# Local attention: q and k projected with tokens on the partitions, normalised per head from 128x8 sums

### Which function is being tuned?

```python
def _layer(x, wqkv, qs, ksc, wo, lg, lb, w1, b1, w2, b2):
    h = shift_token(x)                       # second half of the features from the token before
    q, k, v = split(h @ wqkv)                # 8 heads of 64
    q = l2norm(q) * qs                       # t / norm over the 64 features of a head
    k = l2norm(k) * ksc
    q = q * cos * scale + rotate_half(q) * sin * scale
    k = k * cos / scale + rotate_half(k) * sin / scale
    # each window of 128 queries sees its own 128 keys and the 128 before them
    sim = where(mask, -max, 8.0 * q @ k.T)
    o = softmax(sim) @ v
    x = x + o @ wo
    h = layernorm(shift_token(x)) * lg + lb
    a, g = split(h @ w1 + b1)
    return x + (a * gelu(g)) @ w2 + b2
```

### What does the change do?

In `window_stage` the shifted tokens become the stationary operand, read straight from `YL`, and q, k and v are each two products of 128x512 with tokens on the partitions, in banks of their own. DVE multiplies q and k by the rotation tables (which `mixing_stage` has multiplied by the per-feature scales, on POOL) and sums the squares per head; POOL adds the two parts. The inverse norms are Ln and Exp of 128x8 numbers, separately for k and q. k is scaled by its own; that of q enters as the `scale` of the softmax's Exp. q and k are then transposed on TensorE and copied to `kt` (DVE) and `qt` (ACT). The mask is added by DVE together with the maxima, one operation per head (128x256), which writes the masked scores to SBUF. Half of the weights' normalisation goes to POOL. The halo window's k and v move into the prologue. The functions for q that mirror those for k are left out below, as are small helpers.

```diff
@@ window_stage @@
+def window_stage(nc, g, d, tag, layer, halo, ahead=()):
     with ExitStack() as ctx:
         s = Scope(nc, ctx, tag)
+        NA, KW, RN = OWN // WIN, 2 * WIN, 2
         ...
+        sqq, sqk, t1q, t2q, t1k, t2k, xq, xk = (s.sb(n, [P, HID]) for n in "sqq sqk t1q t2q t1k t2k xq xk".split())
         ...
+        rq = s.sb("rq", [P, 2, HEADS])
         ...
+        sc = s.sb("sc", [P, 2, 2, MH, KW])
         ...
+        p_t, p_s = ([s.ps(f"{n}{e}") for e in range(2)] for n in ("p_t", "p_s"))
+        p_w = p_v
         ...
         with nc.Block() as block:
             @block.sync
             @block.gpsimd
             def _(pool):
+                if not halo:
+                    pool.memset(kt[:, :, 1, :], 0.0).then_inc(s_ini, 1)
+                    pool.memset(v[:, 2, :], 0.0).then_inc(s_ini, 1)
+                    pool.wait_ge(s_ini, 2)
+                def keys(b):
+                    pool.wait_ge(s_rdk, kb(b) + 1)
+                    pool.tensor_tensor(t1k[:, :], t1k[:, :], t2k[:, :], ALU.add).then_inc(s_ak, 1)
+                    pool.wait_ge(s_ak, kb(b) + 1)
+                    pool.wait_ge(s_rnk, kb(b) + 1)
+                    pool.wait_ge(s_tk, kb(b))
+                    pool.tensor_tensor(heads(xk[:, :]), heads(t1k[:, :]), per_head(rk[:, :]), ALU.mult).then_inc(s_nrk, 1)
+                def queries(b):
+                    pool.wait_ge(s_rdq, b + 1)
+                    pool.wait_ge(s_tq, b)
+                    pool.tensor_tensor(xq[:, :], t1q[:, :], t2q[:, :], ALU.add).then_inc(s_aq, 1)
+                def normalise(a, r):
+                    pool.wait_ge(s_rc, upto(a, NJ, 2 * r + 2))
+                    pool.tensor_tensor(pr[:, r, 1, :, :], pr[:, r, 1, :, :],
+                                       sm[:, r, 1, :].rearrange("p (m o) -> p m o", o=1).to_broadcast([P, MH, KW]),
+                                       ALU.mult).then_inc(s_prp, 1)
+                if halo:
+                    keys(-1)
+                queries(0)
+                keys(0)
+                for a in range(NA):
+                    n, more = a + 1, a + 1 < NA
+                    normalise(a, 0)
+                    if more:
+                        keys(n)
+                    normalise(a, 1)
+                    if more:
+                        queries(n)
             @block.tensor
             def _(pe):
+                def project(p_x, w_x, b, sem):
                     for k in range(DK):
+                        ins = pe.matmul(p_x[:, :], tokens(b, k), w_x[:, k, :], start=(k == 0), stop=(k == DK - 1))
+                    ins.then_inc(sem, 1)
+                def project_k(b):
+                    pe.wait_ge(s_rdk, kb(b))
+                    project(p_k, wk, b, s_pk)
                 ...
+                def turn_keys(b):
+                    pe.wait_ge(s_nrk, kb(b) + 1)
+                    pe.wait_ge(s_ke, kb(b))
+                    if b > 0:
+                        pe.wait_ge(s_ta, upto(b - 1, RN, 1))
+                    turn(p_t[1], xk, s_tk)
+                def turn_queries(b):
+                    pe.wait_ge(s_aq, b + 1)
+                    pe.wait_ge(s_ke, kb(b) + 1)
+                    turn(p_t[1], xq, s_tq)
+                def turn_weights(a, j):
+                    r, e = j // 2, j % 2
+                    pe.wait_ge((s_prd, s_prp)[e], upto(a, RN, r + 1))
+                    if j == 0:
+                        pe.wait_ge(s_ta, upto(a, RN, 0))
+                    elif j == 1:
+                        pe.wait_ge(s_qe, a + 1)
+                    else:
+                        pe.wait_ge(s_td, upto(a, RN, j - 1))
+                    turn(p_t[j == 1], pr[:, r, e, :, :].rearrange("p m n -> p (m n)"), s_tp)
+                def scores(a, r):
                     if r == 0:
+                        pe.wait_ge(s_qe, a + 1)
+                        pe.wait_ge(s_ke, kb(a) + 1)
+                        if not halo:
+                            pe.wait_ge(s_ini, 2)
+                    pe.wait_ge(s_mx, max(0, upto(a, NJ, 2 * r)))
                     for mi in range(MH):
                         m = r * MH + mi
                         for e in range(2):
                             own = slice(64 * e, 64 * e + 64)
+                            ins = pe.matmul(p_s[e][:, mi * KW:(mi + 1) * KW], qt[own, m, :], kt[own, m, :, :], start=True, stop=True,
+                                            tile_position=(64 * e, 0))
                             if mi == MH - 1:
                                 ins.then_inc(s_sc, 1)
                 ...
+                if halo:
+                    project_k(-1)
+                    project_v(-1)
+                project_q(0)
+                project_k(0)
+                if halo:
+                    turn_keys(-1)
+                project_v(0)
+                turn_keys(0)
+                turn_queries(0)
+                scores(0, 0)
+                for a in range(NA):
+                    n, more = a + 1, a + 1 < NA
+                    if more:
+                        project_k(n)
+                    scores(a, 1)
                     if more:
                         project_q(n)
+                    turn_weights(a, 0)
+                    turn_weights(a, 1)
                     if more:
                         project_v(n)
+                    values(a, 0)
+                    turn_weights(a, 2)
+                    if more:
+                        turn_keys(n)
+                    turn_weights(a, 3)
+                    values(a, 1)
+                    if more:
+                        turn_queries(n)
+                    output(a, more)
                     if more:
                         scores(n, 0)
             @block.scalar
             def _(act):
                 act.preload_act_table_set(EXP)
+                def square_k(b):
+                    act.wait_ge(s_pk, kb(b) + 1)
+                    act.wait_ge(s_ssk, kb(b))
+                    act.activation(sqk[:, :], p_k[:, :], ACT.Square).then_inc(s_sk, 1)
                 ...
+                def root_k(b):
+                    act.wait_ge(s_nk, kb(b) + 1)
+                    act.wait_ge(s_nrk, kb(b))
+                    act.activation(lk[:, :], nk[:, :], ACT.Ln, scale=float(2 ** LN_SHIFT)).then_inc(s_lk, 1)
+                    act.wait_ge(s_lk, kb(b) + 1)
+                    act.activation(rk[:, :], lk[:, :], ACT.Exp, scale=-0.5, bias=g["bias"][:, 1:2]).then_inc(s_rnk, 1)
                 ...
+                def query_copy(b):
+                    act.wait_ge(s_tq, b + 1)
+                    act.wait_ge(s_sc, NJ * b)
+                    act.activation(qt[:, :, :].rearrange("p m n -> p (m n)"), p_t[1][:, :], ACT.Copy).then_inc(s_qe, 1)
+                def exps(a, r, e):
                     j = 2 * r + e
+                    act.wait_ge(s_mx, upto(a, NJ, j + 1))
+                    act.wait_ge(s_tp, max(0, upto(a - 1, NJ, j + 1)))
                     for mi in range(MH):
+                        h = 2 * (r * MH + mi) + e
+                        act.activation(pr[:, r, e, mi, :], sc[:, r, e, mi, :], ACT.Exp, bias=nm[:, r, e, mi:mi + 1],
+                                       scale=rq[:, a % 2, h:h + 1], accum_out=sm[:, r, e, mi:mi + 1]).then_inc(s_ex, 1)
                 ...
+                if halo:
+                    square_k(-1)
+                    value_copy(-1)
+                square_q(0)
+                if halo:
+                    root_k(-1)
+                square_k(0)
+                root_q(0)
+                root_k(0)
+                value_copy(0)
+                query_copy(0)
+                for a in range(NA):
+                    n, more = a + 1, a + 1 < NA
+                    exps(a, 0, 0)
+                    exps(a, 0, 1)
+                    if more:
+                        square_k(n)
+                    exps(a, 1, 0)
+                    exps(a, 1, 1)
+                    turned(a, 1)
+                    if more:
+                        root_k(n)
+                        square_q(n)
                         value_copy(n)
+                    turned(a, 3)
+                    if more:
+                        root_q(n)
+                    act.wait_ge(s_o, upto(a, NJ, NJ))
+                    act.wait_ge(s_wo, a)
+                    act.activation(os_[:, :, :].rearrange("p m n -> p (m n)"), p_o[:, :], ACT.Copy).then_inc(s_oe, 1)
+                    if more:
+                        query_copy(n)
             @block.vector
             def _(dve):
+                def rotated(b, p_x, t1, t2, at, sem):
+                    x, to = heads(p_x[:, :]), heads(t2[:, :])
+                    dve.tensor_tensor(heads(t1[:, :]), x, turn_table(b, at).to_broadcast([P, HEADS, DH]), ALU.mult)
+                    half = DH // 2
+                    dve.tensor_tensor(to[:, :, 0:half], x[:, :, half:], turn_table(b, at + 1)[:, :, 0:half].to_broadcast([P, HEADS, half]), ALU.mult)
```

(132 more changed lines are left out.)

276 lines of the change are left out of this document (64 added, 212 removed).

### What did one profiled run look like?

One profiled execution on the slowest core, in us unless ns is written; L12 is line 12 of the kernel. 1 busy time (PEld: TensorE's weight loads), 2 busy tenths in 40 slices (PEclk: granted clock), 3 DMA queues, 4 the chain that ended last, 5 costly groups with the idle time before them and its releaser, 6 DMA issues. The chain is left out here.

```text
span 1008.6 us, 12258 instructions; the slowest of 8 cores (965.6 to 1008.6 us)
## 1 busy us (share of the span) xinstructions
PE 819.2 (81%) x4376; PEld 504.1 (50%) x4376; DVE 455.8 (45%) x1019; ACT 395.8 (39%) x844; POOL 98.8 (10%) x113
## 2 busy tenths in 40 slices
PE   4797389999976899878977383889977978999697
PEld 2383134443323777755545131556645655665464
DVE  1537556774223445653075534266642214455122
ACT  2320044446643333421232343566733325555231
POOL 0005000000000000000000000343300023222000
PEclk9965578889997899876999887899997877888787
DMA  7358900000030000001000070500000000000000
GB/s 217 105 146 149 248 12 3 1 2 3 1 126 1 1 1 1 1 2 42 1 1 1 24 227 4 174 2 1 1 1 1 0 1 1 1 1 1 1 1 26
DMA packets 29515, 38.55 MB, mean 38 GB/s; under 512 B 5080, under 2 KB 20056, under 8 KB 29328
## 3 DMA queue, kind: packets, MB, share of 16 engines
q1 hardware_dynamic: 29456, 37.78, 14.0%
HBM read 31.75 MB, written 5.92 MB: 37 GB/s over the span
## 5 line engine op out<-in xcount | busy, mean ns | idle before, releaser
L774 ACT ACTIVATE ca_pt<-ca_p_s 128x512 f32<-128x512 f32 (+3 forms) x192 | 79.7, 494 | 112.9 <-PE ca_p_s L686 94.7
L790 DVE TENSOR_REDUCE ca_mp<-ca_p 128x1 f32<-128x512 f32 (+3 forms) x152 | 80.5, 558 | 44.3 <-PE ca_p L664 22.0
L664 PE MATMUL ca_p<-ca_ks,ca_qs 96*128 96x512 bf16 (+3 forms) x152 | 56.5, 393 | 20.2 <-issue 14.2
L683 PE MATMUL ca_p_s<-ca_qs,ca_ks 99*128 99x512 bf16 (+3 forms) x192 | 55.8, 362 | 2.3 <-DMA ca_qs<-ca_mt 2.1
L1547 ACT ACTIVATE lo_pr<-lo_p_s,lo_nm 128x256 f32<-128x256 f32 x80 | 36.9, 473 | 35.8 <-DVE lo_nm L1615 35.8
L664 PEld LDWEIGHTS ca_p<-ca_ks,ca_qs 96*128 96x128 bf16 x152 | 15.7, 107 | 62.8 <-issue 32.6
L695 PE MATMUL ca_p_o<-ca_pt,ca_vg 128*32 128x512 f32 (+3 forms) x384 | 44.8, 542 | 0.7 <-DVE ca_osb L813 0.7
L1615 DVE TENSOR_REDUCE lo_nm<-lo_p_s 128x2 f32<-128x512 f32 x40 | 25.8, 686 | 33.6 <-PE lo_p_s L1430 33.5
L2171 DVE SCALAR_TENSOR_TENSOR ml_hh<-ml_p_a,g_ml_vec,ml_ge 128x320 f32<-128x320 f32 x24 | 13.2, 551 | 59.0 <-ACT ml_ge L2138 59.0
L1386 PE MATMUL lo_p_q<-lo_gx,g_lo_wq 128*128 128x128 f32 x176 | 27.2, 319 | 15.2 <-POOL lo_gx L1362 15.2
L2138 ACT ACTIVATE ml_ge<-ml_p_g,g_ml_vec 128x320 f32<-128x320 f32 x24 | 12.7, 527 | 64.4 <-PE ml_p_g L2102 64.4
(11 more groups left out here) (329 smaller groups left out, 1755.2 us busy)
## 6 DMA issues: line engine op xcount, KB each, us to landing
part_dram<-sp_part SPq DMA_DIRECT2D x12, 256.0 KB, 3.0
g_ml_w<-in_mlp_w_dram SPq DMA_DIRECT2D x2, 1536.0 KB, 14.2
ca_qs<-part_dram SPq DMA_DIRECT2D x18, 128.0 KB, 9.5
ca_ks<-part_dram SPq DMA_DIRECT2D x18, 128.0 KB, 10.0
v_dram<-sp_v SPq DMA_DIRECT2D x2, 1024.0 KB, 5.3
g_wmod<-in_wmod_dram SPq DMA_DIRECT2D x1, 1536.0 KB, 11.5
ca_vg<-v_dram SPq DMA_DIRECT2D x3, 512.0 KB, 12.7
g_tab<-in_tab_dram SPq DMA_DIRECT2D x1, 1536.0 KB, 12.1
```

What stands on the lines that cost most here:

```text
L664: ins = pe.matmul(bank[:, 0:c1 - c0], qs[r][0:R0, j, t * P:(t + 1) * P], ks[r][0:R0, j, c0:c1], start=True, stop=not diag)
L683: ins = pe.matmul(p_s[j][:, c0:512], ks[u][0:R0 + 3, j, kt * P:(kt + 1) * P], qs[u][0:R0 + 3, j, n * 512 + c0:(n + 1) * 512], start=True, ...
L774: act.activation(pt[:, st % 2, j, c0:512], p_s[j][:, c0:512], ACT.Exp).then_inc(s_ex, 1)
L790: dve.tensor_reduce(mp[:, t, c, j:j + 1], bank[:, 0:c1 - c0], AX_X, ALU.max).then_inc(s_mx[n % 2], 1)
```

### How long did it take before?

| what | value |
|---|---|
| time, median of 3 runs | 982.37 us (981.03 to 1015.57) |
| profiled execution | one of the three times 982.37, 981.03 and 1015.57 us (which, the page does not say); span of its slowest core 1008.6 us (cores 965.6 to 1008.6) |
| PE busy | 819.2 us (81%), 4376 matmuls |
| PEld busy | 504.1 us (50%) |
| DVE busy | 455.8 us (45%) |
| ACT busy | 395.8 us (39%) |
| POOL busy | 98.8 us (10%) |
| first matmul of layer 0's attention | at 629.5 us |
| last addition to `Z` of layer 1's attention | at 940.7 us |

### What was expected?

TensorE bounds attention before, a chain across engines after: four windows a layer, some 5.5 us longer each, less savings, make layers about 7 and 16 us longer, about +20 with clock gains. Forecast 1002 us, 8 in 10 between 972 and 1024.

### Faster or slower?

Change in run time: +6.9%.

The kernel after takes 1045.47 us (median of 4 runs, 1042.08 to 1055.39), the kernel before on the same chip 981.7 us (median of 4 runs, 978.8 to 1015.57; without the longest 981.03): 1.069 times as long, 95% interval 1.0636 to 1.0744. That is +64 us where +20 was forecast. That ratio, and the kernel times of the experiments, leave out runs in which the cores of one die showed a lower clock than the others; on the chip of the first four experiments that leaves none of the kernel before and one or two of each other kernel, so these are read by the length of a window in their traces.

The account below looks back on a forecast made before the run.

Parts of the forecast that it names:

- the side: Whole kernel: slower by over 2%, chance 0.50, against 0.35 for within 2% and 0.15 for faster by over 2%.
- TensorE bounds the kernel before where the change acts; afterwards a chain does: Local attention windows: TensorE falls from 19.0 us a window to 13 to 14; a chain across engines then sets the pace.
- Two more table loads a window, all four in the chain: ScalarE, every window: four table loads of 1.28 us instead of two, for separate roots of k and q, all in the chain.
- The output product ahead of the scores lengthens the window: Window's end: copies and output product, now ahead of the next scores, take the chain from 22.3 to 25 us.
- About 25 us a window: Full attention windows: the chain from the start of one window's scores, added through every engine, comes to about 25 us.
- 5.5 us more a window, from 19.0 and 19.9 us before: Four windows a layer: each some 5.5 us longer than the 19.0 us of layer 0 and 19.9 of layer 1.
- The last window about 17 us: Last window of each layer, without a successor: takes about 17 us.
- The halo window in the prologue gives about 10 us back: Layer 0: the halo window moved into the prologue gives about 10 us back.
- The memsets and token copies that go give a little: Attention layers: the memsets and token copies that go give a little time back, with no number.
- A less loaded TensorE gets a few us back through its clock: Elsewhere in the kernel: a less loaded TensorE may be granted a few us.
- the sums of 7 and 16: Attention layers: layer 0 comes out about 7 us longer and layer 1 about 16 us.

Follow-up runs that it names:

- the first four experiments: On the kernel after: one table set, 1002.73 us; q's square earlier, 1039.74; next scores earlier, 1038.94 and 1039.77. On the kernel before: one table set, 990.75 us.

### Why was the prediction right on the side and wrong on the size?

The main cause, shown: the change made a window of the local attention layers wait on a chain that crosses all engines, with four table loads of 1.28 us on ScalarE and the output product in it. A window took 27.4 us instead of 19.06. With the table set that holds both Ln and Exp, and with that line changed alone, it took 20.6 us at best (at a mean clock of 0.92) and 21.5 to 23.4 otherwise. With that, the next scores ahead of the output product, and q's square ahead of k's root, the kernel took 980.52 us against 980.44 of the kernel before and 1045.47 of the kernel after. Fewer TensorE operations bought next to nothing in between: at full clock TensorE's 18.4 us a window became 15.0 in that last kernel, and the window was only 0.2 us shorter; most of its windows ran at a lower clock and took 20.1 us or more.

Step by step:

- *TensorE bounds the kernel before where the change acts; afterwards a chain does.* Right, though the chain lay close behind: when the roots of q and k were taken apart in the kernel before, which puts 3.1 us more a window on ScalarE, a window grew by 2.4 us at full clock. TensorE was busy for 18.4 of 19.0 us of a window before; without the sums and rotations it was put at 13 to 14 us, and took 15.0 at full clock. After, it was busy for 57.3 of 82.4 us of three windows, though its work there ran at a mean clock of 0.81.
- *Two more table loads a window, all four in the chain.* Right, and more costly than their own time: taking out 5.1 us of loads gave 6.8 us where a window took 20.6. Putting two more loads a window into the kernel before, by taking the roots of q and k apart and nothing else, cost 31 us (ratio 1.031), of which the split's longer Lns and Exps are a small part. Taking its two out gave 0.14 us a window. The Trainium skill, "ScalarE: Activation LUTs", section "Table sets: the hidden batching unit", names the set that holds both functions; by its rule the loads are avoidable, and the trace of the kernel with that set shows none in the window.
- *The output product ahead of the scores lengthens the window.* Right: changing the order back, loads kept, took 3.35 us off most windows.
- *About 25 us a window.* This is the step that failed most: the term was mis-sized, and measured 27.4 us. From the start of the scores the chain was put at 11, 14, 17.8, 19.3, 22.3 and 25 us after the Exps and a copy, k's root, VectorE's copy, the last transposes' copy, q's root and the output product; in the trace these ended at 11.0, 14.1, 18.1, 20.0, 23.1 and 27.4 us. Most of the miss is in the last step: copies and output product were put at 2.7 us and took 4.3. The product took 3.79 us of it, where it had taken 2.05 at full clock in the kernel before, because TensorE, which had been idle for much of the time before it, ran it at a granted clock of 0.50. The last transposes took 1.09 us for the same reason, where four others in the window took 0.66 at a higher clock. A VectorE operation on 128x8 numbers took 0.92 us and one on 128x2 numbers 0.65, instead of 0.17 and 0.16, each beside a GpSimd operation.
- *5.5 us more a window, from 19.0 and 19.9 us before.* Wrong at its base as well. The 19.9 us for layer 1 was a mean over four intervals, the last of which is the short last window (13.7 us), on a core whose clock was low there (21.9 us for the others). At full clock both layers stood at 19.06 us, so the difference is 8.4 us.
- *The last window about 17 us.* It took 20.1 us, 5.3 and 6.6 us more than before.
- *The halo window in the prologue gives about 10 us back.* This failed: the saving was counted, and the table loads at the head of the layer were not. From layer 0's first matmul to its first addition the kernel before took 51.9 us and the kernel after 51.6. The work ahead of the loop has three roots there, with six table loads, and the first window behind it is itself some 8 us longer. With the one table set it took 41.3 us, and the kernel before with that set still 52.1: the 10 us were there, and the loads ate them.
- *The memsets and token copies that go give a little.* No number was given, but four windows at 5.5 us make 22 us a layer, and the sums of 7 and 16 leave this term 5 to 6 us a layer. In layer 1 the way to the first addition grew from 39.5 to 43.8 us with a window 8.4 us longer in it, so about 4 us came back (an estimate, and it does not tell this term from others).
- *A less loaded TensorE gets a few us back through its clock.* In the attention layers the other way round: the granted clock fell from 0.95 to 0.78. Outside them a little came back: on core 1 the stretch between the layers took 55.3 instead of 58.0 us (clock 0.90 and 0.91) and the one behind them 60.1 instead of 61.6 (0.90 and 0.86).

Together: the two layers grew by 30.3 and 36.0 us on the same core, where 7 and 16 were summed. Of these 66 us the six full windows are 50.5, the two last windows 12, and the ways to the first additions 4. The side was right by the mechanism that was named; the size failed on the length of a window and on the 10 us from the halo window.

### What carries over to other kernels?

Before moving work off the engine that bounds a loop, add up the path from one iteration's first step to the next one's, through every engine in its program order; it becomes the bound the moment the full engine is relieved. In this case two table loads a window could be had for 0.14 us while another engine was full and the path had slack, and cost their whole length or more once the path set the pace: keep Ln and Exp in one set, and issue the next iteration's first step ahead of this one's last. Take a loop's length from single intervals at one clock, not from a mean that holds the last iteration.

### What did the runs show of the hardware?

In the kernel after, TensorE ran at half its clock after it had waited, so a wait cost twice. Stretches of the kernel after (TensorE's busy time first after the length, the granted clock third from the end): the output product, the first part of the next window, the waits of its middle, and the value products:

```profile
740.70:744.40 3.70, 3.68 (x16) 3.49 (x16) 0.00 (x0) 0.46 (x1) 0.00 (x0) 0.50 0.02 4
744.40:755.50 11.10, 8.90 (x37) 4.49 (x37) 8.90 (x33) 5.90 (x19) 2.31 (x2) 0.98 0.00 1
757.30:762.60 5.30, 0.66 (x4) 0.42 (x4) 3.49 (x7) 2.21 (x4) 3.26 (x3) 0.93 0.00 0
762.60:768.10 5.50, 4.11 (x24) 3.04 (x24) 0.57 (x1) 4.20 (x7) 0.00 (x0) 0.50 0.00 0
```

After 5.3 us in which TensorE worked for 0.66, the clock fell to 0.50 (1.2 of 2.4 GHz), and rose again only behind the output product. With the loads gone the same product ran at 1.00 and took 2.05 instead of 3.79 us. The Trainium skill, "TensorE: Matmul & The Clock Gate", section "HAM oscillation — how this bites in real kernels", describes this kind of return to the low clock after idle gaps; the trace agrees.

VectorE's tiny operations on SBUF ended with the GpSimd operation beside them. One of 128x8 numbers began at 761.06 us and took 0.92 us, GpSimd's addition of two 128x512 tiles in SBUF lay from 760.69 to 761.95; the scaling of the maxima took 0.65 us beside another such addition and 0.16 us elsewhere, while VectorE's reads of PSUM beside them kept their length (0.42 us). The Trainium skill, "GPSIMD Engine Reference", section "1. Specifications", says that the SBUF interfaces are shared between the two engines, with contention when VectorE reads in a two-port mode or has two SBUF inputs. That fits the scaling, which reads two tiles in SBUF; the one of 128x8 numbers reads one, so by this it would have to run in a two-port mode, which the trace does not show. No run isolates either.

The softmax's Exp of 128x256 numbers took 588 ns instead of 473 with a per-partition scale as well as a bias, and its input in SBUF instead of PSUM. The Trainium skill, "ScalarE: Activation LUTs", section "What ACT_TABLE_LOAD costs", puts each per-partition operand at about 93 ns; the trace's 115 ns holds both changes.
